# Weights turned in bf16 with their scales applied as a row, feed-forward turns as products with a diagonal

## The edit

Weight units: the rounded values q, which bf16 holds exactly, are written in bf16 and turned in bf16, all 8 blocks of a unit in one go. The scale is applied after the turn, where it belongs to a column of the turned block. For that, VectorE transposes the largest values in blocks of 32x32, four small DMAs store them to a DRAM scratch, and one DMA spreads them over all 128 partitions, into the place of w0 and w1 itself; one VectorE operation multiplies by them on the way out of PSUM. ScalarE's `dequantised` and `turned` are gone. Feed-forward: TensorE multiplies the rounded activation with a diagonal matrix of the scales, made by ScalarE, in place of a product on GpSimd (VectorE for the input) and a turn. The last update moves from two GpSimd operations to one of VectorE. Copies of values, probabilities and attended rows move from VectorE to ScalarE, and the order of all engines' lists and of the DMA queue is new.

```diff
-        TURNED_BEFORE_CONTEXT = (3, 4, 5, 6)
+        TURNED_BEFORE_CONTEXT = (2, 3, 4, 5)
             def scales(dve, u):
...
                 if u >= RING:
-                    dve.wait_ge(prep_deq, u - RING + 1)
+                    dve.wait_ge(prep_scaled, 2 * (u - RING) + 2)
+                    dve.wait_ge(largest_stored[r], 64 * (u // RING))
...
-                dve.tensor_scalar(u_abs[:, r, :], u_abs[:, r, :], LEAST, None, ALU.max).then_inc(prep_scale, 1)
+                dve.transpose(u_row[:, r, :], u_largest[:, r, :]).then_inc(prep_scale, 1)
             def rounded(pool, u):
-                pool.tensor_tensor(u_scaled[:, r, :, :], u_scaled[:, r, :, :], u_power[:, u % 2, :, :], ALU.subtract)\
-                   .then_inc(prep_round, 1)
-            def dequantised(act, u):
...
+                pool.tensor_tensor(power, u_scaled[:, u % SCALED, :, :], power, ALU.subtract).then_inc(prep_q, 1)
-            def turn(pe, u, half):
...
-                for k in range(KD):
-                    last = pe.transpose(bank[7][:, k * P:(k + 1) * P], u_scaled[:, r, half * KD + k, :], ident)
+            def turn(pe, u):
+                pe.wait_ge(prep_q, u + 1)
+                if u:
+                    pe.wait_ge(prep_T_sb, u)
...
+                for k in range(2 * KD):
+                    last = pe.transpose(bank[7][:, :].bitcast(BF16)[:, k * P:(k + 1) * P],
+                                        u_power[:, u % RING, k, :], ident_bf)
-            def turned(act, u, half):
-                act.wait_ge(prep_T, 2 * u + half + 1)
-                act.copy((w0, w1)[half][:, u, :], bank[7][:, :]).then_inc(prep_T_sb, 1)
+            def turned(dve, u):
+                dve.wait_ge(prep_T, u + 1)
+                dve.wait_ge(largest_spread[u], 16)
+                dve.scalar_tensor_tensor(out=w01[:, :, u, :], in0=w01[:, :, u, :].bitcast(F32), scalar=LEAST,
+                                         in1=bank[7][:, :].bitcast(BF16).rearrange("p (h c) -> p h c", h=2),
+                                         op0=ALU.max, op1=ALU.mult).then_inc(prep_T_sb, 1)
+            def store_largest(sp, u):
+                sp.wait_ge(prep_scale, 4 * u + 4)
+                for b in range(P // BLOCK):
+                    sp.dma_start(unit_largest[u][:, b * BLOCK:(b + 1) * BLOCK],
+                                 u_row[b * BLOCK:b * BLOCK + 2 * KD, u % RING, :]).then_inc(largest_stored[u % RING], 16)
+            def spread_largest(sp, u):
+                sp.wait_ge(largest_stored[u % RING], 64 * (u // RING + 1))
+                sp.dma_start(w01[:, :, u, :].bitcast(F32),
+                             unit_largest[u].rearrange("(h k) p -> h (k p)", h=2).unsqueeze(0).broadcast_to([P, 2, D]))\
+                  .then_inc(largest_spread[u], 16)
             def turn_d(pe, t, g):
-                    last = pe.transpose(bank[5 + g % 2][:, (c - a) * P:(c - a + 1) * P], f_scaled[:, c, :], ident)
+                    last = pe.matmul(bank[5 + g % 2][:, (c - a) * P:(c - a + 1) * P], f_dq[:, g % 2, c - a, :],
+                                     f_diag[:, g % 2, c - a, :], start=True, stop=True)   # both F32R; turn_x likewise
+            def diagonal_d(act, t, g):            # diagonal_x: the same for the 4 chunks of the input
...
+                for c in range(a, b):
+                    last = act.activation(f_diag[:, g % 2, c - a, :], ident, ACT.Copy, scale=f_abs[:, c:c + 1])
-        class ffn_pool:
-            def dequantise(pool, t, g):
...
-                pool.tensor_tensor(f_scaled[:, a:b, :], f_scaled[:, a:b, :], spread(f_abs[:, a:b]), ALU.mult)\
-            def update(pool, t):
...
-                pool.tensor_tensor(f_gated, f_e, gates[:, 3:4].broadcast_to([P, D]), ALU.mult).then_inc(ffn_gated, 1)
-                pool.tensor_tensor(xs[:, t, :], xs[:, t, :], f_gated, ALU.add).then_inc(updated["ffn"], 1)
+            def update(dve, t):
+                dve.wait_ge(ffn_e, t + 1)
+                dve.scalar_tensor_tensor(out=xs[:, t, :], in0=f_e, scalar=gates[:, 3:4], in1=xs[:, t, :],
+                                         op0=ALU.mult, op1=ALU.add).then_inc(updated["ffn"], 1)
# ScalarE now has values_context, values_rows, turned_p_late, attended_late (the same copies as VectorE's before)
# DMA queue: the 14 store_largest and spread_largest stand among the loads, and tokens(1) before raw(2)
```

More of the change, by code:

```diff
@@ L230, in build @@
         prep_sum = sem("prep_sum")
-        prep_round = sem("prep_round")
-        prep_deq = sem("prep_deq")
+        prep_q = sem("prep_q")
+        ident_ready = sem("ident_ready")
+        blocks_clear = sem("blocks_clear")
+        largest_stored = [sem(f"largest_stored{r}") for r in range(RING)]
+        largest_spread = [sem(f"largest_spread{u}") for u in range(UNITS)]
         prep_T = sem("prep_T")
@@ L265, in scaled, with bf16_identity @@
                 act.wait_ge(prep_scale, 4 * u + 3)
-                if u >= RING:
-                    act.wait_ge(prep_T, 2 * (u - RING) + half + 1)
+                if u >= SCALED:
+                    act.wait_ge(prep_q, u - SCALED + 1)
                 for c in range(half * KD, half * KD + KD):
-                    last = act.activation(u_scaled[:, r, c, :], u_raw[:, r, c, :], ACT.Copy, scale=u_inv[:, r, c:c + 1])
+                    last = act.activation(u_scaled[:, u % SCALED, c, :], u_raw[:, r, c, :], ACT.Copy,
+                                          scale=u_inv[:, r, c:c + 1])
                 last.then_inc(prep_scaled, 1)
+            def bf16_identity(act):
+                act.wait_ge(tables_loaded, 32)
+                act.copy(ident_bf, ident).then_inc(ident_ready, 1)
             def powers(dve, u):
@@ L290, in rounded @@
             def rounded(pool, u):
-                r = u % RING
+                power = u_power[:, u % RING, :, :]
                 pool.wait_ge(prep_sum, u + 1)
-                pool.tensor_tensor(u_scaled[:, r, :, :], u_scaled[:, r, :, :], u_power[:, u % 2, :, :], ALU.subtract)\
-                   .then_inc(prep_round, 1)
-            def dequantised(act, u):
[L297 to L302, removed]
@@ L304, in turn @@
-            def turn(pe, u, half):
[L305 to L311, removed]
+                pool.tensor_tensor(power, u_scaled[:, u % SCALED, :, :], power, ALU.subtract).then_inc(prep_q, 1)
[3 more added lines that the diff above has]
+                    pe.wait_ge(prep_T_sb, u)
+                else:
+                    pe.wait_ge(ident_ready, 1)
+                if u in TURNED_BEFORE_CONTEXT:
+                    before = TURNED_BEFORE_CONTEXT.index(u)
@@ L854, in attended, with values_context, values_rows, turned_p_late @@
                 last.then_inc(attn_pv_act, 1)
+            def values_context(act, t):
+                act.wait_ge(attn_vc, t + 1)
+                act.copy(a_v[SEQ:P, t, 0, :], bank[7][0:SEQ, 0:KV * HD])
+                act.copy(a_v[0:SEQ, t, 1, :], bank[7][SEQ:P, 0:KV * HD]).then_inc(attn_vc_sb, 1)
+            def values_rows(act, t):
+                act.wait_ge(attn_vx, t + 1)
+                act.copy(a_v[0:SEQ, t, 0, :], bank[6][0:SEQ, 0:KV * HD])
+                act.copy(a_v[SEQ:P, t, 1, :], bank[6][SEQ:P, 0:KV * HD]).then_inc(attn_vx_sb, 1)
+            def turned_p_late(act, t, j):
+                act.wait_ge(attn_pT, t * 4 + j + 1)
+                act.copy(a_pT[:, j * 512:(j + 1) * 512], bank[j][:, :]).then_inc(attn_pT_late, 1)
+            def attended_late(act, t, j):
+                act.wait_ge(attn_pv, t * 4 + PV_ORDER.index(j) + 1)
+                if t:
+                    act.wait_ge(attn_o, t)
+                for to, source in gathered(j):
+                    last = act.copy(to, source)
+                last.then_inc(attn_pv_late, 1)
         class attn_dve:
@@ L887, in weights @@
                                   a_inv[:, part].unsqueeze(2).broadcast_to([P, 4, P]), ALU.mult).then_inc(attn_soft, 1)
[L889 to L899, removed]
             def update(dve, t):
@@ L953, in turn_x @@
                 for c in range(KD):
-                    last = pe.transpose(bank[5][:, c * P:(c + 1) * P], f_x[:, c, :], ident)
+                    last = pe.matmul(bank[5][:, c * P:(c + 1) * P], f_xq[:, c, :], f_xdiag[:, c, :], start=True, stop=True)
                 last.then_inc(ffn_xT, 1)
@@ L1023, in gelu, with diagonal_x @@
                 else:
-                    act.wait_ge(prep_T, 2 * UNITS)
+                    act.wait_ge(prep_T, UNITS)
                 act.activation(f_act[:, a:b, :], bank[g][:, 0:(b - a) * P].rearrange("p (k c) -> p k c", c=P),
                                ACT.Gelu, scale=1.0 / (FP8_MAX * FP8_MAX)).then_inc(ffn_gelu, 1)
+            def diagonal_x(act, t):
+                act.wait_ge(ffn_xq, t * XQ + 4)
+                if t:
+                    act.wait_ge(ffn_xT, t)
+                for c in range(KD):
+                    last = act.activation(f_xdiag[:, c, :], ident, ACT.Copy, scale=f_xabs[:, c:c + 1])
```

(143 more changed lines are left out.)

432 lines of the change are left out of this document (205 added, 227 removed).

## What the kernel has to compute

```python
def _quant_dequant_fp8(x):                 # rows, chunks of 128
    amax = jnp.max(jnp.abs(xr), axis=-1, keepdims=True)
    scale = jnp.maximum(amax, 0.0001) / FP8_MAX          # 448
    q = (xr / scale).astype(jnp.float8_e4m3fn)
    return q.astype(jnp.float32) * scale
W0d, W1d, Xd = map(_quant_dequant_fp8, (W0, W1, X))      # W0 1792x512, W1 512x1792, bf16
D = gelu(Xd @ W0d.T + bias0).astype(bfloat16)
E = _quant_dequant_fp8(D) @ W1d.T + bias1
x = x + jnp.tanh(g_ffn[1]) * E.astype(bfloat16)
```

## Where the time went without the edit

| what | value |
|---|---|
| median of 3 runs (lowest to highest) | 216.49 us (216.4 to 217.94) |
| profiled execution: time / span of the slowest core | 216.18 us / 213.9 us |
| spans of the 8 cores | 210.8 to 213.9 us |
| TensorE matmul busy | 176.5 us (83%) |
| VectorE busy | 154.6 us (72%) |
| ScalarE busy | 146.3 us (68%) |
| GpSimd busy | 49.5 us (23%) |
| chain that ended last | PE 45%, ACT 26%, issue 15%, DVE 6%, POOL 3%, DMA 3% |
| DMA traffic | 16.44 MB, mean 77 GB/s |

### One profiled run, no edit

How to read it: one execution, slowest core, us unless ns; L and a number is a source line. 1 busy time by engine, 2 the same in 40 slices (tenths; PEclk the granted TensorE clock), 3 DMA queues, 4 the chain that set the end, 5 groups by cost and what they waited for, 6 DMA issues and landing times.

```text
span 213.9 us, 2948 instructions; the slowest of 8 cores (210.8 to 213.9 us)
## 1 busy us (share of the span) xinstructions
PE 176.5 (83%) x886; PEld 117.1 (55%) x886; DVE 154.6 (72%) x365; ACT 146.3 (68%) x453; POOL 49.5 (23%) x49
## 2 busy tenths in 40 slices
PE   0376977999999999979999998997899972895670
PEld 0142745464455579977899884465554541453430
DVE  2898995888799796728999698979574578076620
ACT  2868657866949699999899999979732520235420
POOL 0244103031133133400312321310012031011154
PEclk9999559999999999999999999999769997558555
DMA  4899999102010200249810000000000000000002
GB/s 136 283 253 292 270 369 316 49 0 98 3 49 2 51 0 15 87 91 276 267 58 3 0 0 0 5 0 2 0 0 0 3 0 0 0 0 0 0 0 98
DMA packets 7986, 16.44 MB, mean 77 GB/s; under 512 B 1186, under 2 KB 1443, under 8 KB 7972
## 3 DMA queue, kind: packets, MB, share of 16 engines
q1 hardware_dynamic: 7972, 16.27, 25.1%
HBM read 15.74 MB, written 0.52 MB: 76 GB/s over the span
## 4 chain that ended last, share of the span: by engine, by line
PE 45%; ACT 26%; issue 15%; DVE 6%; POOL 3%; DMA 3%; POOLq 1%; SPq 1%; ACTq 0%; DVEq 0%
PE bank L768 10%; ACT u_scaled L301 9%; ACT u_scaled L269 6%; PE bank L718 4%; PE bank L724 4%; PE bank L314 3%; PE bank L543 3%; PE bank L975 3%; DMA ctx_sb<-in_ctx 3%; ACT w L319 3%; ACT a_o L853 2%; PE bank L757 2%; PE bank L998 2%; POOL f_scaled L1128 2%; PE bank L397 2%
## 5 line engine op out<-in xcount | busy, mean ns | idle before, releaser
L293 POOL TENSOR_TENSOR u_scaled<-u_scaled,u_power 128x1024 f32<-128x1024 f32 x14 | 29.8, 2129 | 81.3 <-DVE u_scaled L287 81.3
L269 ACT ACTIVATE u_scaled<-u_raw,prep_small 128x128 f32<-128x128 bf16 x112 | 35.4, 395 | 3.9 <-DVE prep_small L261 3.8
L301 ACT ACTIVATE u_scaled<-u_scaled,prep_small 128x128 f32<-128x128 f32 x112 | 34.5, 400 | 0.0
L768 PE MATMUL bank<-wo,a_o 128*128 128x512 f32 x48 | 21.9, 594 | 1.0 <-ACT a_o L853 1.0
L710 PE MATMUL bank<-a_nT,wqkv 128*128 128x128 f32 x192 | 22.5, 275 | 0.0
L314 PE MATMUL bank<-ident_sb,u_scaled 128*128 128x128 f32 x112 | 18.3, 288 | 4.7 <-ACT w L319 2.3
L710 PEld LDWEIGHTS bank<-a_nT,wqkv 128*128 128x128 f32 x192 | 21.9, 192 | 0.1
L254 DVE TENSOR_REDUCE prep_small<-u_raw 128x8 f32<-128x1024 bf16 x14 | 17.0, 1213 | 6.5 <-DMA u_raw<-in_W 4.8
L319 ACT CAST w<-bank 128x512 fp32r<-128x512 f32 x28 | 16.4, 588 | 7.2 <-PE bank L314 7.0
L1036 ACT ACTIVATE f_scaled<-f_act,small 128x128 f32<-128x128 bf16 x28 | 9.1, 392 | 17.9 <-DVE small L1097 17.9
L314 PEld LDWEIGHTS bank<-ident_sb,u_scaled 128*128 128x128 f32 x112 | 13.5, 148 | 11.8 <-issue 5.5
(11 more groups left out here) (147 smaller groups left out, 345.1 us busy)
## 6 DMA issues: line engine op xcount, KB each, us to landing
u_raw<-in_W SPq DMA_DIRECT2D x14, 256.0 KB, 3.3
wqkv<-in_Wqkv SPq DMA_DIRECT2D x1, 3072.0 KB, 21.7
wo<-in_Wo SPq DMA_DIRECT2D x1, 3072.0 KB, 15.5
wqkv<-in_Wqkv SPq DMA_DIRECT2D x1, 1536.0 KB, 10.5
low_a<-in_A SPq DMA_DIRECT2D x1, 1024.0 KB, 8.6
low_b<-in_B SPq DMA_DIRECT2D x1, 1024.0 KB, 13.8
xs<-in_x SPq DMA_DIRECT2D x2, 256.0 KB, 5.4
ctx_sb<-in_ctx SPq DMA_DIRECT2D x2, 256.0 KB, 6.2
```

The lines of the kernel that those rows point to most:

```text
L269: last = act.activation(u_scaled[:, r, c, :], u_raw[:, r, c, :], ACT.Copy, scale=u_inv[:, r, c:c + 1])
L293: pool.tensor_tensor(u_scaled[:, r, :, :], u_scaled[:, r, :, :], u_power[:, u % 2, :, :], ALU.subtract)\
L301: last = act.activation(u_scaled[:, r, c, :], u_scaled[:, r, c, :], ACT.Copy, scale=u_abs[:, r, c:c + 1])
L768: last = pe.matmul(bank[4][:, :], a_o[:, k, :, :], wo[:, k, :], start=(k == 0), stop=(k == WO_CHUNKS - 1))
```

## Forecast, written ahead of the run

It took TensorE work to bound before 75 us, two engines together from 75 to 130, a feed-forward latency chain from 172. Gains 5 + 4 + 1 + 4 = 14 us, less 1.5 for waits, gave 204 us, range 197 to 212.

## Timing with the edit

The kernel now needs 3.2% less time.

The kernel after takes 210.14 us (median of 4 runs, 209.64 to 210.18) where the kernel before takes 217.22 us: a ratio of 0.968 (95% interval 0.963 to 0.973), 3.2% faster. So the gain is 6.4 us by the medians without it and about 7 us by the ratio. The profiled execution took 210.18 us, its slowest core 208.4 us. The forecast was 204 us.

What follows compares the result with a forecast made beforehand.

Steps and rivals of the forecast that it cites:

- Two engines share the limit from 75 to 130 us, and of ScalarE's 14 us only about 5 reach the end: 75 to 130 us: ScalarE nets -14 us, VectorE +3, TensorE perhaps -4; TensorE and VectorE then limit, about 5 us gained.
- Before 75 us another 4 us: Before 75 us: shorter turns and missing ScalarE steps give 4 us, partly paid back by broadcast loads on nearly full DMA engines.
- From 130 to 172 us about -1 us: 130 to 172 us: -1 us, with attended rows copied by ScalarE alone, about 2.5 us later, just ahead of the feed-forward start.
- The tail gains 4 us: Feed-forward tail: GpSimd's multiply, the input-scale product and a shorter last update leave the latency chain, about 4 us gained.
- The strongest way to the other side, late loads behind VectorE's scales: DMA queue waits for VectorE's scales, weights arrive late, VectorE holds bank 7 and every turn: 220 us; slower given 0.07.
- The discount of 1.5 us for new in-order waits: Whole kernel: 1.5 us taken off the summed gain of 14 us for new in-order waits.

## Afterwards

### Why the prediction was right in direction and nearly twice too large

The measured gain is about 7 us; 12.5 us were forecast (204 us, range 197 to 212), so the time, 210.14 us, lies inside the range, near its upper end. The main cause of the gain: in the long stretch from the experts' update of tile 1 to the attention update of tile 0 ScalarE and TensorE were both full (63.6 and 62.4 of 64.9 us), and the change relieved both. TensorE's waits for ScalarE fell from 2.5 to 0.5 us and its own work by 3.8 us (about 1.6 of these only moved to ahead of the stretch), after which TensorE alone set the time (58.6 of 59.1 us). Runs show it from both sides. In the kernel before, shorter turns alone changed nothing that can be told (ratio 0.998, 0.993 to 1.002), a ScalarE with 18 us less work alone gave 1.3 to 1.5%, and the two together 2.7% (ratio 0.973, 0.958 to 0.988). In the kernel after, giving TensorE the turns' old work back, by issuing every turn twice, took the whole gain away (ratio to before 0.997 instead of 0.968).

Point by point:

- *Two engines share the limit from 75 to 130 us, and of ScalarE's 14 us only about 5 reach the end.* The mechanism held, and the number by a little luck. The stretch fell from 65.0 to 59.2 us, 5.8 us on cores 4 to 7, but about 1.6 us of that are TensorE's work that the new order does ahead of the experts' update instead (32 query products, 3.7 us, and 4 turns, 0.6 us, went there; 8 value products, 2.7 us, came the other way). Without them it is some 4.2 us, an estimate. The weight turns in the stretch fell from 8.0 us (52 blocks) to 4.9 us (64 blocks). VectorE's new operation was put at 1.3 us and took 1.21; a unit's turns fell from 0.88 to 0.45 us of TensorE.
- *Before 75 us another 4 us.* This step failed, by more than its size: the update of tile 1 by the experts came 2.2 us later than before (median of cores 4 to 7), not earlier. The relief itself was there at least in part: the old order with the light ScalarE (its dequantising as one operation per unit) reached this point 3.2 us earlier, some of it perhaps by a higher granted clock. In the change three things took its place. First, the moved work of the point above, about 1.6 us of the 2.2. Tile 0's mixing update came 4.9 us earlier because 24 key products and 8 value products of the context were no longer ahead of it (about 4 and 2.8 us); then the way to tile 1's experts took 40.6 us instead of 33.5, because TensorE had 38.7 us of work in it instead of 33.2: 24 more key products (2.9 us), the 32 query products (3.7 us) and 4 turns of tile 0's rows (0.7 us), less 2.5 us for the weight turns. Second, TensorE idled more up to that point, 17.8 us instead of 15.1 on core 6. Third, the products of the Fourier tables ahead of the first update took 19.6 to 21.9 us on cores 4 to 7, where the same 68 took 16.9 to 19.1 before. The second and third together outweigh the shorter weight turns, which fell from 7.6 to 3.7 us up to the experts' update (core 6). Neither doubled turns (41.1 us) nor leaving the broadcasts out (40.6 us) changed the second way by more than 0.6 us, and VectorE's added operation didn't hold TensorE there: its waits, 2.0 us, were for other operations of ScalarE (1.6) and VectorE (0.4). No run put back the old order, so what each move in the lists costs stays open.
- *From 130 to 172 us about -1 us.* The number held: the stage to attention of tile 1 fell from 28.4 to 27.9 us on cores 4 to 7, and to 27.1 us in two further runs of the new code. The clock hides more than that: 28.4 us were at a granted clock of 1.00, the new code's times at 0.88 to 0.94, and the one core of the run with the two swaps in ScalarE's list that kept 1.00 took 25.95 us.
- *The tail gains 4 us.* This step failed: the tail fell by 0.3 us. Its terms were real: the last update took 0.75 us instead of 1.04 + 1.26, and the small operation of VectorE that took 0.51 to 0.78 us beside GpSimd's product took 0.17 us without it. But the sum looked only at what left the latency chain, not at what the new lists put into it. From the attention update of tile 1 to ScalarE's first scaling in the feed-forward part it took 17.7 us instead of 15.3 (slowest cores), because rounding steps of tile 0 stand among tile 1's on VectorE (1.4 us more, even with the product of input and scale gone; read from the timelines, no run tested it) and a second gelu stands ahead of the scaling on ScalarE (1.0 us). From that scaling to the end it took 20.8 us instead of 23.6. Two swaps in ScalarE's list, a scaling ahead of a gelu and a scaling ahead of a copy, gave 1.8 us of the tail back (38.6 to 36.8 us), and that kernel took 207.87 us.
- *The strongest way to the other side, late loads behind VectorE's scales.* It did not happen. Without the 56 stores, the 14 broadcasts and their waits the kernel took 212.38 us against 217.57 for the kernel before on the same chip, a ratio of 0.976 to 0.980 where the change itself has 0.968, so it was no better off than with them, though the traffic had grown from 16.4 to 23.9 MB. By the first stage (37.6 us without, 38.3 and 38.9 with) they cost at most about 1 us.

Stage by stage, on cores 4 to 7, the change gave +2.2 - 5.8 - 0.5 - 0.3 = -4.4 us where the forecast had -4 - 5 - 1 - 4 = -14: 6.2 us of the difference lie ahead of the experts of tile 1 and 3.7 in the tail. With the moved work put back, the first two are about +0.6 and -4.2. (One profiled execution of each kernel is behind this; the timed runs say 7 us, the spans of the slowest cores 5.5.) The discount of 1.5 us for new in-order waits was right in kind and too small: in the tail alone such steps took about 3.7 of the 4 us.

The Trainium skill prices ScalarE's operations in "ScalarE: Activation LUTs", section "What ACT_TABLE_LOAD costs": 186 ns plus 0.833 ns per column, 93 ns more for a scale given per partition. An estimate from that page is 1,132 ns for 1,024 columns; the trace of the kernel with ScalarE's dequantising as one operation has 1,154.

### What to carry to other kernels

Where two engines are each over 95% busy in a stage, price a relief by what the second still has to do there, and test the reliefs singly: here, in the long stretch, one gave 0.8 us, the other 1.7 and both 3.3. A mark between stages holds only as long as the same work stands ahead of it; where the lists were reordered, count the products on each side before a stage is called longer or shorter. After such a change the second engine is the limit, so its own work is the next thing to cut. In a latency-bound tail, write out each engine's list in its new order and walk the chain; what stands ahead of a step counts as much as what was removed.

### What the runs showed of the hardware

- Turned back to back at a granted clock of 1.00, eight 128x128 bf16 blocks took TensorE 0.45 us (56 ns each), four f32 blocks 0.44 us (110 ns each), though the record of a single one shows 219 and 276 ns from start to end. The Trainium skill gives about 275 ns for a bf16 turn inside a kernel ("TensorE: Matmul & The Clock Gate", "Part 4: PE-mode transpose"); for a row of turns the trace's 56 ns decides.
- Fourteen loads that spread 4 KB over 128 partitions, 512 KB written each, landed a median of 6.1 us after issue; without them the two stages behind the first kept their lengths (40.6 and 59.2 us).
- VectorE's multiplication of 1,024 columns with a bf16 operand in PSUM took 1.21 us, the same as its f32 addition of 1,024 columns in SBUF (1.22 us).
